# Second scan's front: step sizes and the B, C rows placed after half of the inner products, one cast on ScalarE, one add moved ahead

**Profiler page.** The page is one execution under the profiler, slowest core; times in us unless marked ns, Lnnn a source line. Parts: engine busy times, 40 slices in busy tenths (PEclk is TensorE's granted clock), DMA queues, the critical chain, the costliest instruction groups (busy, mean ns, idle before and its releaser), DMA issues. The chain is left out here.

```text
span 717.2 us, 11170 instructions
## 1 busy us (share of the span) xinstructions
PE 630.6 (88%) x3402; PEld 448.3 (62%) x3414; DVE 534.9 (75%) x791; ACT 418.2 (58%) x869; POOL 254.1 (35%) x195
## 2 busy tenths in 40 slices
PE   3889999999999989978999999997788789988655
PEld 1666777767769856444666666665438678877223
DVE  5773444434544325289899999999999999999998
ACT  1465556555655456676778877884755656655310
POOL 0102222121300034000442644261106866777873
PEclk9799999999999999999999999999899999999799
DMA  8600000000068921023798899999853536553113
GB/s 282 205 4 9 12 12 4 11 11 8 12 177 246 352 79 38 8 62 91 172 214 199 214 242 208 202 227 259 212 111 107 168 116 170 161 148 105 33 44 84
DMA packets 61677, 89.99 MB, mean 125 GB/s; under 512 B 7713, under 2 KB 36257, under 8 KB 61633
## 3 DMA queue, kind: packets, MB, share of 16 engines
q1 hardware_dynamic: 41472, 57.96, 26.7%
q0 software_dynamic: 9408, 26.22, 17.4%
q10 hardware_dynamic: 10752, 5.24, 2.4%
HBM read 54.67 MB, written 14.81 MB: 97 GB/s over the span
## 5 line engine op out<-in xcount | busy, mean ns | idle before, releaser
L1645 DVE TENSOR_REDUCE nmax<-PS 128x1 f32<-128x128 f32 (+7 forms) x128 | 96.3, 752 | 102.7 <-PE PS L1046 102.0
L1074 PE MATMUL PS<-ROOM 128*128 128x512 f32 (+3 forms) x384 | 143.0, 492 | 0.5 <-ACT ROOM L708 0.5
L708 ACT COPY ROOM<-PS 128x512 f32<-128x512 f32 (+1 forms) x192 | 86.1, 484 | 90.6 <-PE PS L1058 89.8
L715 ACT ACTIVATE ROOM<-PS,nmax 128x128 f32<-128x128 f32 (+7 forms) x128 | 95.8, 749 | 31.8 <-DVE nmax L1645 30.0
L570 POOL DMA_DIRECT2D ROOM<-ROOM x32 | 28.6, 893 | 169.7 <-DVE ROOM L1744 169.7
L1058 PE MATMUL PS<-CST,ROOM 128*128 128x128 f32 x576 | 85.6, 276 | 3.3 <-ACT ROOM L708 3.3
L1074 PEld LDWEIGHTS PS<-ROOM 128*128 128x128 f32 x384 | 65.5, 192 | 30.3 <-issue 26.9
L535 POOL DMA_INDIRECT rows_in<-XN,slot x48 | 73.4, 1529 | 27.4 <-DVE slot L1545 14.2
L1043 PE MATMUL PS<-LATER 128*128 128x512 f32 (+2 forms) x192 | 73.8, 494 | 8.3 <-ACT ROOM L715 6.9
L1058 PEld LDWEIGHTS PS<-CST,ROOM 128*128 128x128 f32 x576 | 64.1, 142 | 24.4 <-issue 16.6
L549 POOL TENSOR_TENSOR QL<-ROOM,QH 128x512 fp32r<-128x512 f32 x16 | 20.6, 1288 | 154.6 <-ACT QH L683 154.6
(11 more groups left out here) (182 smaller groups left out, 1211.2 us busy)
## 6 DMA issues: line engine op xcount, KB each, us to landing
ROOM<-bc_rows SPq DMA_DIRECT2D x32, 512.0 KB, 4.4
ROOM<-ROOM POOLq DMA_DIRECT2D x32, 512.0 KB, 6.7
LATER<-in_w SPq DMA_DIRECT2D x48, 256.0 KB, 2.9
ROOM<-in_w SPq DMA_DIRECT2D x32, 321.0 KB, 4.0
rows_in<-zero SPq DMA_DIRECT2D x20, 256.0 KB, 3.3
X<-GA POOLq DMA_DIRECT2D x12, 256.0 KB, 7.6
LATER<-rows_in SPq DMA_DIRECT2D x24, 128.0 KB, 3.0
rows_out<-ROOM ACTq DMA_DIRECT2D x24, 128.0 KB, 2.3
```

The lines of the kernel that those rows point to most:

```text
L708: nc.scalar.copy(dst, src).then_inc(s_ed, 1)
L715: nc.scalar.activation(PR[:, s, 0:nk], sc[:, 0:nk], ACT.Exp, bias=nmax[:, i % 4:i % 4 + 1], accum_out=rsum[:, i:i + 1]).then_inc(s_ex, 1)
L1074: r = mm(PS[:, 6, lo:BANK], V[:, j, :], PT[:, 4 * group + j, lo:BANK], start=j == 0, stop=True, skip_group_check=True)
L1645: nc.vector.tensor_reduce(nmax[:, i % 4:i % 4 + 1], sc[:, 0:(i + 1) * P], AX_X, ALU.max, negate=True).then_inc(s_nm, 1)
```

**Old kernel.**

- time, median of 3 runs: 720.34 us (718.86 to 721.65)
- profiled execution: own time, span: 719.07 us, 717.2 us
- busy: TensorE, VectorE, ScalarE, GpSimd: 630.6, 534.9, 418.2, 254.1 us
- mean granted TensorE clock: 0.967
- VectorE busy from 500 to 530 us: 28.35 us
- VectorE busy from 530 to 555 us: 23.97 us
- VectorE busy from 579 to 640 us: 60.18 us

**Task.**

```python
def _L1_attn_ref(x, W_in, W_delta, b_delta, W_B, W_C, A_log, D_param, W_out):
    x_and_res = x @ W_in
    u, res = (x_and_res[..., :d_inner], x_and_res[..., d_inner:])   # d_inner = 256
    u = silu(u)
    delta = softplus(u @ W_delta + b_delta)
    Bm, Cm = u @ W_B, u @ W_C                                       # 16 states each
    A = -exp(A_log)
    # h = exp(d_t * A) * h + d_t * B_t * u_t ;  y_t = sum over states of h * C_t
    y = scan(...) + u * D_param
    y = y * silu(res)
    return y @ W_out
```

**Change tried.** The front of the second scan is done in another order: four inner products (u), the step sizes, the B, C rows, and then the other four inner products (res). The last four inner products use banks 5 and 6 instead of banks 2, 0, 1 and 0, 1; their waits follow the banks. The first bfloat16 cast of the B, C rows moves from VectorE to ScalarE, behind `step_parts(1)`; VectorE's split keeps its middle values in CS instead of S2b[1], so the exponent no longer waits for the split. On VectorE the add of one (in the call of `step_parts(1)`) moves from behind ranks and slots to ahead of `gated(0)`.

```diff
-        INNER_BANKS = ((0, 1, 5, 6, 0, 1, 5, 6), (0, 1, 2, 0, 1, 2, 0, 1))
+        INNER_BANKS = ((0, 1, 5, 6, 0, 1, 5, 6), (0, 1, 2, 0, 5, 6, 5, 6))
...
# ScalarE
+            def bc_high():
+                act.wait_ge(s_bp, 2)
+                act.wait_ge(s_zf, 16 * zero_fills)
+                nc.scalar.copy(R3[0:32, :], PS[0:32, 0:2, :].rearrange("p a n -> p (a n)")).then_inc(s_rh, 1)
+
             def step_exponent(b):
 
                 act.wait_ge(s_da1, 5 * b + 4)
-                if b:
-                    act.wait_ge(s_r3, 1)
                 nc.scalar.activation(S2b[b], S1b[b], ACT.Exp, scale=-1.0).then_inc(s_da1, 1)
...
-            inner(1)
+            inner(1, range(4))
+            step_parts(1)
+            bc_high()
+            inner(1, range(4, 8))
             pair_in(2, 0)
-            step_parts(1)
             step_exponent(1)
             gate_exp(2)
             logarithm(1)
...
# TensorE
-                    if b and q >= 3:
-                        pe.wait_ge(s_ue2, 8 + q - 2)
+                    if b and q in (4, 5):
+                        pe.wait_ge(s_dr, 4 + q - 2)
+                    elif b and q >= 3:
+                        pe.wait_ge(s_ue2, 8 + (1 if q == 3 else q - 1))
...
-                        pe.wait_ge(s_ue2, 16 if b else 2 + k)
+                        pe.wait_ge(s_ue2, 12 if b else 2 + k)
...
             def bc_rows(b):
-                pe.wait_ge(s_ue2, 16 if b else 4)
+                pe.wait_ge(s_ue2, 12 if b else 4)
...
-            inner(1)
+            inner(1, range(4))
+            step_sizes(1)
             bc_rows(1)
+            inner(1, range(4, 8))
             turn_pair(2, 0, 2)
-            step_sizes(1)
             ranks(2)
             pe.wait_ge(s_dr, 8)
+            pe.wait_ge(s_ue2, 16)
             early_steps((2,))
...
# VectorE
             def bc_parts():
 
-                dve.wait_ge(s_bp, 2)
-                dve.wait_ge(s_zf, 16 * zero_fills)
+                dve.wait_ge(s_rh, 1)
                 bcr = PS[0:32, 0:2, :].rearrange("p a n -> p (a n)")
-                rest, mid = S2b[1][0:32, 0, :], S2b[1][0:32, 1, 0:BANK].bitcast(BF16)
-                link(cp(R3[0:32, :], bcr))
+                rest, mid = CS[0:32, 0, :], CS[0:32, 1, 0:BANK].bitcast(BF16)
                 link(tt(rest, bcr, R3[0:32, :], ALU.subtract))
...
             bc_parts()
+            lost, less, more, times = step_parts(1)
             gated(0)
             take_ranks(2)
             place(2)
-            lost, less, more, times = step_parts(1)
             lost()
             less()
```

More of the change, by code:

```diff
@@ L297, in build @@
         s_r3 = sem("bc_split_ready")
+        s_rh = sem("bc_high_ready")
         s_as = sem("decay_rates_ready")
```

**Predicted.** The prediction took VectorE to bound the kernel where the change acts, so its inputs' arrival counts. It summed 720.3 + 1.2 + 2.4, with the last two effects about cancelling, to 724.0 us, range 718.5 to 727.0.

**After the run.** Change in run time: +0.61%.

The changed kernel took 725.09 us (median of 24) against 720.86 us before (median of 24): ratio 1.0061, 95% interval 1.0044 to 1.0078, slower by 4.4 us (0.61% of 720.86; the two medians differ by 4.2 us). The two profiled spans, 722.0 and 717.2 us, differ by 4.8 us; in the later one the mean granted TensorE clock is 0.953, against 0.967.

What follows compares the result with a forecast made beforehand.

Steps and rivals of the forecast that it cites:

- one of two waits: VectorE, front of the second scan: idle about 2.4 us before the split's rest, then 2.4 us more for the exponent.
- its 3.6 us: VectorE: all its later work, said to have run without a gap, starts 3.6 us late.
- The wait for the B, C rows: VectorE at the split: idles about 2.4 us until ScalarE's cast ends near 532.3, resuming 1.2 us later than before.
- 1.2 and 2.4 us: Terms added to 720.3 us: the split's rest taken up 1.2 us later, and 2.4 us idle for the exponent.
- The wait for the exponent: VectorE after the split, ending at 536.8: idles a further 2.4 us, the exponent coming at about 539.2, as late as before.
- The second scan getting 1 us back from experts further ahead: Second scan: may win back 1 us as the experts on TensorE get further ahead.
- The later slots and the scan of state 1: Slots and GpSimd scatters come later still, behind the moved add; the scan at 570.00 us might lose its 4.9 us stall.
- the strongest rival of the prediction: Scan at 570.00 us took 7.18 us, such scans 2.3; if the shift dissolves that 4.9 us stall, time about 719 us.
- The two effects that were to cancel: Later slots with the GpSimd scatters behind them, against 1 us won back in the second scan: about cancelling.
- The chain of waits that ended last: Given as a reason that VectorE bounds the kernel: this chain is nearly all VectorE.

**Why the prediction held, and where its terms were off.**

The prediction was 724.0 us, 3.6 us above the 720.3 us then known for the kernel before; 725.09 us were measured, 4.4 us above the kernel before (interval 3.2 to 5.6). In what follows, the front is the time on VectorE from its read of the gate logits (the scores by which tokens choose their experts) to the first drive, which is the first product of the second scan. In the profiles it grew from 28.44 to 32.59 us.

**The main cause is the add of one moved up in VectorE's queue.** It needs the exponent, and the exponent is ready no earlier after the change than before: 12.65 us after VectorE read the gate logits before, 13.17 us after it now (541.73 less 528.56). Where the add stood behind the gate product, the ranks and the slots, that lateness was hidden under their work; ahead of them, it holds them up. Moved alone, with everything else as before, the add made the kernel 0.64% slower (724.41 against 719.86 us, interval 0.40 to 0.88%). With the B, C rows put back ahead of the step sizes, the changed kernel is 0.62% slower than the kernel before (0.32 to 0.91%) with the add ahead, and level with it (ratio 1.0005, 0.9983 to 1.0027) with the add behind. This last kernel still has the inner products in two halves, their other banks and the cast on ScalarE, so none of these costs anything that shows. The prediction treated the add's move as one of two waits; it did not see that the add sets the sum by itself: its 3.6 us are, but for rounding, the exponent's 539.2 us less the 535.5 us at which VectorE had ended the split of the B, C rows before. With only the add put back in the changed kernel about half of the loss stayed (ratio 1.0029, 1.0007 to 1.0052), and VectorE still waited for the cast of the B, C rows, 4.29 us in that profile. So the order on TensorE makes a wait of its own once the add is out of the way, though what it costs in time is not clear of the noise (1.0029 and 1.0005, whose intervals overlap). While the add is ahead, the order makes no difference that shows (1.0061 and 1.0062).

The Trainium skill, page "PSUM — Partial Sum Buffer", section "Engine vs sequencer instructions", says that the queues of ScalarE and VectorE are strict FIFO. The trace agrees: in the changed kernel VectorE stood idle for 2.46 us at the add, from 10.73 us after the read of the logits on, with the gate product behind it; in the kernel before, where the gate product stands ahead of the add, it ran 8.91 us after that read without a wait.

**The wait for the B, C rows: right in kind, 2.4 us predicted, 3.02 us measured.** The rows came late because the step sizes went ahead of them. The step sizes took 8.63 us, not the 7.03 that were read from the trace before, which adds 1.6 us; the fourth Silu of u, behind which they start, came 0.7 us earlier against the logits, and the cast took 1.00 us, not 1.20. This leaves the 0.6 to 0.7 us. The views of TensorE by stretch, of the changed kernel, show the clock behind the 1.6 us; columns are length, busy time of each engine with the number of instructions, granted clock, DMA share, GB/s:

```profile
513.00:518.00 5.00, 5.00 (x8) 2.05 (x8) 4.72 (x4) 1.46 (x3) 0.86 (x1) 0.51 1.02 269
521.70:525.20 3.50, 3.50 (x5) 1.69 (x6) 3.37 (x4) 0.00 (x0) 0.01 (x1) 0.56 0.89 199
525.20:530.30 5.10, 5.10 (x13) 1.95 (x13) 4.80 (x9) 3.80 (x6) 1.72 (x2) 1.00 0.54 108
```

The step sizes ran from 521.70 us on at a granted clock of 0.56 for 3.5 us, which is mostly the lower level, 1.2 GHz, and then at 1.00, which is 2.4; before the change they ran wholly at 1.00. This wait does not stand beside the one for the exponent but inside it: with the B, C rows put ahead again, and the add still ahead, the wait moved to the add (6.06 us there) and nothing was won. So adding 1.2 and 2.4 us gave a fair total for the front, but not a price for either part.

**The wait for the exponent: 2.4 us predicted, 2.46 us measured.** The chain of four Silus, pair copy, table load and exponent on ScalarE ran as it was read from the trace before. On ScalarE the exponent stands behind the cast, so a later cast moved both. The front as a whole grew by 4.15 us where 3.6 were predicted; the difference is the 0.6 us by which the wait for the rows was longer.

**The second scan getting 1 us back from experts further ahead: this step failed.** VectorE's wait for TensorE at state 1 went from 0.99 us to 0.71 us only, in its timeline before and after:

```profile
565.24 1.22 DVE L1897 TENSOR_TENSOR ROOM<-ROOM,PS 128x1024 f32<-128x1024 f32 x1 [0.99 <-PE PS L1332]
```

```profile
571.04 1.22 DVE L1905 TENSOR_TENSOR ROOM<-ROOM,PS 128x1024 f32<-128x1024 f32 x1 [0.71 <-PE PS L1340]
```

So the later work had not run without a gap before, as the prediction has it. The experts did not get ahead: ScalarE's queue has the first decays and the skip ahead of the next pair's copy, and the decays wait for VectorE's last product of the front. ScalarE's timeline after the change, and the TensorE line that waits for it:

```profile
561.15 2.19 ACT L900 ACTIVATE ROOM<-ROOM,a_sc 128x1024 f32<-128x1024 f32 x2 [4.53 <-DVE ROOM L1870]
563.25 2.17 ACT L868 ACTIVATE ROOM<-ROOM,d_par 128x1024 f32<-128x1024 f32 x2
565.33 0.35 ACT L825 COPY ROOM<-PS 128x256 f32<-128x256 f32 x1
```

```profile
565.82 0.66 PE L1260 MATMUL PS<-CST,LATER 128*128 128x128 f32 x2 [4.42 <-ACT ROOM L825]
```

**The later slots and the scan of state 1: both effects came, and largely cancelled.** In the kernel before, one scan of state 1 took 7.18 us where such scans take 2.27, beside two adds of GpSimd. The slots were ready 5.4 us later against the logits (549.25 less 528.56 is 20.69, before 15.27), so GpSimd's scatters and its first adds came later. The scan's stall of 4.9 us did go, as the strongest rival of the prediction had it, but state 1's products with C, which overwrite what GpSimd's adds read, then waited 2.28 and 1.07 us for the same adds. The net gain was about 1.6 us, not 4.9. So the gap shrank from 4.15 us at the first drive to 2.50 us at the first drive of state 2.

**In part luck.** The two effects that were to cancel did not do so as foreseen: the 1 us from the experts failed to come, and the wait for GpSimd, which came of the later slots, was made up for by the stall that went. The chain of waits that ended last, given as a reason for VectorE's weight, begins at 580.55 us and says nothing of the front. The range, 718.5 to 727.0 us, would also have held an unchanged time, and the chance of 0.48 for "slower by over 0.5%" was little above the 0.42 for "within 0.5%"; the measured interval, 0.44 to 0.78%, does not quite exclude the latter.

What stays open: the one profile of the changed kernel shows 2.50 us at that point, the timed runs 4.4 us (interval 3.2 to 5.6). Of the 1.93 us that the profile has ahead of the logits, 1.2 us are there before any changed instruction runs (the same scan starts at 505.11 instead of 503.88), and are no effect of the change; the other 0.7 us are a longer wait for a DMA transfer (1.14 us against 0.45), which was 0.75 us or nothing in the other profiles. How often the scan's stall goes cannot be told from single profiles: it also went with the add put back alone and with the B, C rows ahead alone; it stayed with both put back (6.09 us) and where the add alone was moved on the kernel before (6.86 us). That last kernel stood 5.7 us behind the kernel before at state 2 (58.40 against 52.71 us after the logits).

**What to carry to other kernels.**

In an in-order queue an instruction that is moved up takes its wait along: before moving it, set the time its input is ready against the time the queue would reach it, not the time it was run at. Work that hides another engine's latency is to stay ahead of the instruction that needs the result; here one add on the wrong side of 7 us of other work (535.54 to 542.67 before) was worth 0.6%. When two waits stand in one queue, the earlier is free as long as the later input is late anyway (here ratios of 1.0061 with it and 1.0062 without), so each is to be priced with the other removed.

**What the hardware showed that was not expected.**

VectorE's scan with both operands in SBUF and GpSimd's adds from SBUF took turns, by their lengths, though their records overlap. The timelines of GpSimd and VectorE in the kernel before:

```profile
570.36 4.65 POOL L626 TENSOR_TENSOR ROOM<-ROOM 128x1024 f32<-128x1024 f32 x2
```

```profile
570.00 7.18 DVE L1906 TENSOR_TENSOR_SCAN ROOM<-ROOM 128x1024 f32<-128x1024 f32 x1
```

The two adds end at 575.01 and the scan at 577.18, 2.17 us later: of its usual length of 2.27 us all but 0.1 us lies behind them. GpSimd's timeline after the change:

```profile
576.47 10.70 POOL L627 TENSOR_TENSOR ROOM<-ROOM 128x1024 f32<-128x1024 f32 x4
```

There the scan had started at 575.80, 0.67 us ahead of the adds, and took 2.27 us. The product that waits for the first add started at 580.34, 2.27 us after the scan's end at 578.07, as if that add had begun only then. The Trainium skill, page "SBUF — State Buffer", section "SBUF: two separate sides", calls the port pair shared by VectorE and GpSimd an exclusive lock, held for the whole instruction by whichever starts first, also where VectorE has two SBUF inputs and GpSimd reads SBUF. The trace agrees on the exclusion. On who comes first it agrees in the changed kernel, and with both the add and the B, C rows put back, where the adds are recorded 0.73 us ahead of the scan (570.58 and 571.31) and the scan took 6.09 us. It does not in the kernel before, where the scan's recorded start is 0.36 us ahead of GpSimd's and the scan lost, nor with the add alone moved (0.04 us ahead, 6.86 us). Whether there a recorded start is not yet that of holding the port, or GpSimd's is recorded late, no run here shows.

The granted clock in the front changed from profile to profile. In the changed kernel the inner products of 513 to 518 us ran at 0.51; then TensorE was idle for 1.51 us, ran 1.12 us at 1.00, was idle for 0.69 us, and the step sizes behind the fourth Silu of u began at 0.56. With the add put back alone it was the same (0.51, then 1.14 us idle, and 0.54 at the step sizes). With both the add and the B, C rows put back, products at 0.62 and 1.20 us of idle went before, and what follows the fourth Silu, here the B, C rows, ran at 1.00. What decides between the two is not shown. Beginning at the lower level cost 1.5 to 1.8 us (8.63 and 8.83 us against 7.03 to 7.13 for the step sizes), more than the 1.2 us that the moved cast was to save.
